# Setup of a macaron block: rotary tables multiplied on GpSimd, and the wait for the binarised weights' store moved behind the first FFN turn

## The diff under test

The four products move from VectorE's list to GpSimd's, behind its memsets and small loads. `neg_sign` no longer has a tile of its own: it lies in `m.xs[:, 1]`, which outlives the setup. The wait for the store's semaphore leaves the end of the setup and becomes the first wait of `LateWeights.vector`, which VectorE calls between its first and second FFN turns. The semaphore is made outside of the setup for that.

```diff
 def setup_phase(...)
-        binary_out = sem("su_binary_out")
         w = sb("su_w", [P, 4, C])
-        positive, neg_sign = sb("su_positive", [P, 4, C]), sb("su_neg_sign", [P, 4, C])
+        positive = sb("su_positive", [P, 4, C])
+        neg_sign = m.xs[:, 1, 0, 1:4 * C + 1].rearrange("p (i o) -> p i o", i=4)
...
         @block.sync
             sp.wait_ge(weights, 1)
             sp.dma_start(binary, neg_sign[:, :, :]).then_inc(binary_out, 16)
             sp.wait_ge(qkv_in, 16 * LAYERS)
-            sp.wait_ge(binary_out, 16)
...
         @block.gpsimd
+            def table(l, k):
+                pool.wait_ge(t_in, 16 * t_total)
+                return nc.gpsimd.tensor_tensor(
+                    m.tab[:, (l * 2 + k) * NT:(l * 2 + k + 1) * NT, :], base[:, k, :, :, :].rearrange("p t q d -> p t (q d)"),
+                    scales[:, k, l, :, :].rearrange("p q d -> p (q d)").unsqueeze(1).broadcast_to([P, NT, 2 * FD]),
+                    ALU.mult)
+
+            for l in range(LAYERS):
+                for k in range(2):
+                    table(l, k).then_inc(tables, 1)
...
         @block.vector
-            def table(l, k):
-                dve.wait_ge(t_in, 16 * t_total)
-                return nc.vector.tensor_tensor(
...
                 norm.vector_slice(dve, n)
                 if n == 3:
                     binarise()
-                if n >= 5:
-                    table((n - 5) // 2, (n - 5) % 2)
                 if n == 6:
                     dve.wait_ge(turned, 1)
                     nc.vector.tensor_copy(neg_sign[:, :, :], m.bank[7][:, :].rearrange("p (i o) -> p i o", i=4)).then_inc(weights, 1)
-            table(1, 1).then_inc(tables, 1)
...
 class LateWeights:
     def vector(self, dve, bank):
         nc, m = self.nc, self.m
+        dve.wait_ge(self.binary_out, 16)
         dve.wait_ge(self.bias_mm, 1)
```

More of the change, by code:

```diff
@@ L202, in _, with setup_phase @@
             norm.vector(dve)
-def setup_phase(nc, m, a, dst, binary, small_in, aw_in, late):
+def setup_phase(nc, m, a, dst, binary, small_in, aw_in, binary_out, late):
     ctx = ExitStack()
@@ L238, in setup_phase @@
         N = B * T // 512
+        t_total = 6 + 1
         @block.sync
@@ L294, in _ @@
             norm.scalar(act)
-        t_total = 6 + 1
         @block.vector
@@ L314, in binarise @@
                 last.then_inc(scaled, 1)
-            def table(l, k):
-                dve.wait_ge(t_in, 16 * t_total)
-                return nc.vector.tensor_tensor(
-                    m.tab[:, (l * 2 + k) * NT:(l * 2 + k + 1) * NT, :], base[:, k, :, :, :].rearrange("p t q d -> p t (q d)"),
-                    scales[:, k, l, :, :].rearrange("p q d -> p (q d)").unsqueeze(1).broadcast_to([P, NT, 2 * FD]),
-                    ALU.mult)
             dve.wait_ge(c_in, 16)
@@ L372, with __init__ @@
 class LateWeights:
-    def __init__(self, nc, m, ctx, small_in):
-        self.nc, self.m, self.small_in = nc, m, small_in
+    def __init__(self, nc, m, ctx, small_in, binary_out):
+        self.nc, self.m, self.small_in, self.binary_out = nc, m, small_in, binary_out
         self.ln_g, self.ln_b = (ctx.enter_context(nc.sbuf_tensor(n, [P, LAYERS], FP32)) for n in ("ln_g", "ln_b"))
@@ L1714, in stream @@
             return m.xs[:, 0, n // 2, 1 + (n % 2) * 512:1 + (n % 2 + 1) * 512]
-        small_in, aw_in = (ctx.enter_context(nc.semaphore(name)) for name in ("small_in", "aw_in"))
-        late = LateWeights(nc, m, ctx, small_in)
-        setup_phase(nc, m, a, stream, binary, small_in, aw_in, late)
+        small_in, aw_in, binary_out = (ctx.enter_context(nc.semaphore(name)) for name in ("small_in", "aw_in", "binary_out"))
+        late = LateWeights(nc, m, ctx, small_in, binary_out)
+        setup_phase(nc, m, a, stream, binary, small_in, aw_in, binary_out, late)
         clear_semaphores(nc, m)
```

## The computation

```python
x = x + 0.5 * ffn(layernorm(x))
x = x + attn(layernorm(x))
x = x + 0.5 * ffn(layernorm(x))

# in each of ffn's two layers: q and k are normalised, scaled per layer, then rotated
q = l2norm(q) * q_scale[l];  k = l2norm(k) * k_scale[l]
q = q * cos * scale + rotate_half(q) * sin * scale
k = k * cos / scale + rotate_half(k) * sin / scale

# attn: every weight matrix (Wq, Wk, Wv, Wp) is replaced by
alpha = mean(abs(W), axis=1, keepdims=True)
W_b = alpha * sign(W)
```

## The kernel as it stood

| | us |
|---|---|
| median of 3 runs | 2430.64 (2428.3 to 2433.9) |
| profiled execution, time | 2429.81 |
| profiled execution, span | 2426.7 |
| VectorE's last setup instruction ends | 40.77 |
| first transfers of the FFN phase issued | 42.34 |
| first matmul of the FFN phase | 45.18 |

### One profiled run, no edit

How to read it: one execution, slowest core, us unless ns; L and a number is a source line. 1 busy time by engine, 2 the same in 40 slices (tenths; PEclk the granted TensorE clock), 3 DMA queues, 4 the chain that set the end, 5 groups by cost and what they waited for, 6 DMA issues and landing times. The chain is left out here.

```text
span 2426.7 us, 49245 instructions
## 1 busy us (share of the span) xinstructions
PE 2271.1 (94%) x17324; PEld 1079.1 (44%) x17324; DVE 1804.3 (74%) x2550; ACT 1503.4 (62%) x1989; POOL 769.7 (32%) x692
## 2 busy tenths in 40 slices
PE   5999999999998879999999999997999999999996
PEld 2555555555555312222222222223555555555553
DVE  4777677777775579989989899925777677677773
ACT  3566666666665517767767677774666666666663
POOL 3534334344341441113112113004434433433430
PEclk8999999999999859999999999998999999999998
DMA  5221111211210260112112112002111111111111
GB/s 142 45 46 35 44 44 36 47 41 38 44 39 14 67 128 19 40 31 53 35 30 54 34 30 55 3 1 49 43 41 41 39 41 41 42 40 41 40 32 35
DMA packets 156696, 104.53 MB, mean 43 GB/s; under 512 B 105270, under 2 KB 132192, under 8 KB 154272
## 3 DMA queue, kind: packets, MB, share of 16 engines
q1 hardware_dynamic: 122016, 72.32, 13.0%
q0 software_dynamic: 32656, 29.30, 5.2%
q10 hardware_dynamic: 1904, 1.31, 0.2%
HBM read 34.68 MB, written 8.65 MB: 18 GB/s over the span
## 5 line engine op out<-in xcount | busy, mean ns | idle before, releaser
L1514 DVE TENSOR_REDUCE att_neg_half<-psum 128x1 f32<-128x512 f32 x1024 | 655.1, 685 | 33.1 <-PE psum L1415 30.9
L1489 ACT ACTIVATE att_probs<-psum 128x1024 f32<-128x1024 f32 x512 | 496.1, 1021 | 245.4 <-PE psum L1438 243.7
L996 POOL TENSOR_TENSOR f_rot<-f_rot 128x1024 f32<-128x1024 f32 x128 | 302.3, 2362 | 556.9 <-DVE f_rot L874 556.9
L869 DVE TENSOR_TENSOR f_rot<-psum,tab 128x1024 f32<-128x1024 f32 x128 | 156.8, 1225 | 269.5 <-ACT f_sq L716 202.3
L1008 POOL TENSOR_TENSOR f_rot<-f_rot,f_rnorm 128x1024 f32<-128x1024 f32 x128 | 243.6, 1903 | 283.8 <-ACT f_rnorm L733 283.8
L1438 PE MATMUL psum<-Q,K 96*128 96x512 bf16 x1024 | 272.6, 389 | 11.5 <-issue 10.9
L531 PE MATMUL psum<-wqkv,f_hT 128*128 128x512 f32 (+1 forms) x512 | 252.4, 616 | 32.7 <-DMA f_hT<-xs 16.7
L1449 PE MATMUL psum<-att_probs,att_vq 128*9 128x512 f32 x2048 | 272.6, 605 | 0.6 <-ACT att_probs L1489 0.6
L1415 PE MATMUL psum<-Km,Qm 32*128 32x512 bf16 x704 | 167.8, 409 | 13.7 <-DVE psum L1546 11.8
L746 ACT ACTIVATE f_rot<-f_rot 128x1024 f32<-128x1024 f32 x128 | 135.3, 1057 | 70.3 <-DVE f_rot L889 69.8
L874 DVE TENSOR_TENSOR f_rot<-psum,tab 128x512 f32<-128x512 f32 x256 | 163.7, 681 | 0.0
(11 more groups left out here) (149 smaller groups left out, 3733.3 us busy)
## 6 DMA issues: line engine op xcount, KB each, us to landing
f_v_mix<-f_v_cur SPq DMA_DIRECT2D x256, 130.0 KB, 2.3
f_qkT<-f_qkT SPq DMA_DIRECT2D x128, 128.0 KB, 2.2
Q<-qk_parts POOLq DMA_DIRECT2D x16, 576.0 KB, 2.3
K<-qk_parts POOLq DMA_DIRECT2D x48, 192.0 KB, 9.0
f_hT<-xs SPq DMA_DIRECT2D x128, 64.0 KB, 2.1
qk_parts<-prj_parts SPq DMA_DIRECT2D x16, 256.0 KB, 4.7
Qm<-qk_parts POOLq DMA_DIRECT2D x40, 64.0 KB, 2.2
Km<-qk_parts POOLq DMA_DIRECT2D x80, 32.0 KB, 2.4
```

What stands on the lines that cost most here:

```text
L869: nc.vector.tensor_tensor(rot[b][:, :].rearrange("p (q h d) -> p q h d", q=2, h=FH), qk, one, ALU.mult)
L996: nc.gpsimd.tensor_tensor(rot[b][:, :], rot[b][:, :], rot2[b % 2][:, :], ALU.add).then_inc(add_done, 1)
L1489: nc.scalar.activation(probs[u % 2][:, 2 * e:2 * e + 2, :], e_slot(e), ACT.Exp, scale=float(DH) ** -0.5).then_inc(e_done, 1)
L1514: last = nc.vector.tensor_reduce(neg_half[:, q.slot(ahead), row, kc:kc + 1], bank[:, :], AX.X, ALU.max, negate=True)
```

## A guess before measuring

VectorE's list of work at the setup's end was taken as the bound: its end moves from 40.77 to 37.5 us, and 2430.6 - 3.3 = 2427.3 us. The prediction was 2427.4 us, range 2424.5 to 2430.5.

## Measured

Change in run time: +0.21%.

The kernel became slower: a median of 2434.4 us (2428.96 to 2443.08, 20 runs) against 2430.77 us before (2424.66 to 2437.37, 20 runs). The ratio is 1.0021 with a 95% interval from 1.0012 to 1.0029, which is 2.9 to 7.0 us; the two medians alone lie 3.6 us apart. The profiled execution took 2439.85 us, with a span of 2438.0 us; it is one of the slower of its kernel, so its whole span is not used for a difference. What the setup did stands in its rows.

The account below looks back on a forecast made before the run.

Parts of the forecast that it names:

- a few tenths: In VectorE's binarising at 26.6 to 29.3 us, sharing with GpSimd's first product may cost a few tenths of a us.
- the 3.3 us that VectorE was to gain: At the setup's end, VectorE without the four rotary products ends at 37.5 instead of 40.77 us, 3.3 us sooner.
- three of VectorE's four products in its list: Late in VectorE's setup list: one product after the slice ending at 36.2 us, two after the last slice.
- The products on GpSimd: In the setup from 26.7 us, four products take 7.6 to 9.4 us, ending at 34.3 to 36.1 us.
- VectorE's end without the products: At the setup's end, the last slice needs the rstd of 36.69 us and runs to about 37.5 us.
- The moved wait for the store: At the setup's end, the weights' store lands at 39.9 us and would be awaited next, so moving its wait is needed.
- The rival in the prediction: GpSimd's setup products take 4.7 us each and end at 45.5 us, giving about 2435.4 us; slower had chance 0.05.

## Afterwards

### Why the prediction was wrong

The prediction said 2427.4 us, with a range up to 2430.5, and slower by over 0.2% had a chance of 0.05. Measured were 2434.4 us, 0.21% slower (0.12 to 0.29%). The kernel is slower beyond the noise and outside the range; whether it is so by more than 0.2% the interval leaves open.

**The main cause.** GpSimd's four rotary products, which read SBUF, ran during VectorE's binarising of the attention weights and stopped it. The binarising behind its reduce took 2.05 us before (27.22 to 29.27) and 8.43 us after (28.63 to 37.06), and the rest of VectorE's setup work stands behind it. That is 6.4 us lost where the move of the products gives VectorE 3.3 back, so the setup ends later, not earlier. With the products alone moved to GpSimd it took 9.65 us and the kernel was slower by 0.28% (0.12 to 0.44%; 1.6 us of its trace are a wait for the weights' store, which nothing hides there). With the whole change, but the products started right behind the binarising, it took 2.05 us again and the slowdown was gone (ratio 0.9991, 0.9978 to 1.0004). With the other half of the change alone, the weights' tile moved and the wait for its store put later, it took 2.05 us too and the time stayed (ratio 1.0000, 0.9987 to 1.0014).

**The step that failed.** The prediction saw that the first product would meet the binarising, at 26.6 to 29.3 us, and priced it as "a few tenths". In its sum even these are missing: the 3.3 us that VectorE was to gain go in whole. Measured, the meeting cost 6.4 us. The small price fits two engines that share a rate, and these two don't: an operation of VectorE of 0.28 us took 2.24 or 2.38 us, because it ended only when the product of 2.33 to 2.78 us on GpSimd had ended. And it is paid again each time. The order of the rows shows it: between two products one waiting operation of VectorE gets its turn, the next product starts, and the next operation waits for that one. The comparison, the two-input operation and two of the four scalings paid so, until GpSimd had no product left. GpSimd pays much less: its four products took 9.88 us beside the binarising and 9.30 us behind it.

That one operation waits for the other's end stands in the Trainium skill, "SBUF — State Buffer", section "Who interferes with whom": VectorE and GpSimd share one pair of SBUF ports as an exclusive lock, for which a VectorE operation with two SBUF inputs contends with a GpSimd one that reads SBUF, as does one in a mode that uses both ports; the one that issues first keeps it for the whole instruction. By that rule the operations that read one tensor out of PSUM, and the reduce, go on undisturbed. The traces agree: the reduce took 0.67 us inside a product and 0.67 without one, copies from PSUM 0.68 and 0.68, while the two-input operation went from 0.69 to 2.71. The comparison and the scalings have one tensor input in SBUF and were held too. The comparison went through 512 elements a partition in 0.42 us, for which the reduce took 0.67, which fits a mode that uses both ports; no row names the mode, so this is argued and not shown.

**What the prediction priced right.** It names three of VectorE's four products in its list; the first ran at 33.93 us, behind an earlier slice, and nothing in the sum hangs on it. The products on GpSimd were put at 7.6 to 9.4 us; 9.30 undisturbed is inside (9.88 beside the binarising is not). VectorE's end without the products was put at 37.5, that is 8.2 us behind the end of the binarising; with the products held back until the binarising was over it was 37.30, 8.15 us behind. That holds with TensorE at its upper clock: with the products left out it was 9.72 us in a trace where the clock was at its lower level for a part of the stretch. The moved wait for the store was also judged rightly. With the weights' tile and the wait moved and nothing else the time stayed (ratio 1.0000), and with the wait left in the setup and the products gone from VectorE the FFN's transfers were issued 3.15 us behind VectorE's end instead of 1.57, 1.6 us of it for the store. With the products held back VectorE ended 3.5 us sooner than before, much as predicted, but GpSimd then ended at 38.54 and was the last, and the transfers followed it after 2.44 us: they came forward by 1.36 us and not by 3.3.

**Where the 7.2 us in the setup come from.** The first FFN transfers were issued at 49.57 instead of 42.34 us. Of these 7.2 us, 1.4 are from before the binarising began (28.04 against 26.62). They are not the products' doing. The variance matmuls of the slice in front of the binarising started 1.4 us late already (24.99 against 23.57 us), after TensorE had waited 0.87 us for a part of the input, and the first product began only at 26.71. The binarising began at 26.5 to 28.3 in the six traces, with and without the products on GpSimd, so this is scatter. From the reduce's start to the end of the binarising it was 9.02 us instead of 2.65, which adds 6.4. From there to VectorE's end it was 10.95 instead of 11.50 us, which takes 0.55 away where the kernel with the products held back has 3.35 less and the prediction 3.3. 1.4 + 6.4 - 0.55 is the 7.2. The missing 2.8 us go with TensorE's clock: with TensorE idle for 9.55 us (2.29 before) the granted clock went from 1.00 to 0.50 (2.4 to 1.2 GHz) at about 33 us, the next two pairs of matmuls took 2.08 and 1.91 us instead of 1.12 and 1.02, and all of TensorE's work from there to the last slice 7.91 us instead of 5.10, which is the 2.8. This is read from the trace and was not isolated by a run. The hold-up may not be its cause, or not alone: the clock fell in both traces with the hold-up, but also in two of the four without it, around waits of TensorE of 2.29 and 3.03 us, and the same stretch was 1.6 and 1.7 us longer there.

**What of it reaches the end.** Without the scatter the trace has 5.8 us more in the setup, and without the clock's part too it has 3.0. The timed executions are 2.9 to 7.0 us slower, which can't tell the two apart. With the products left out altogether, so that the setup has neither their time nor the hold-up, the kernel took 2426.33 us (ratio 0.9985, 0.9971 to 1.0000): that leans to setup time reaching the end in full, and doesn't prove it. The rest of the profiled execution's 11.3 us longer span lies mostly in the attention phase (3.5 us longer), which took 726 to 737 us in the six traces (from its first row transfer to its last output), and the longest is that of the kernel whose products were held back. So this part is not put down to the change.

**The rival in the prediction.** The way to a slower time that the prediction named was that the products on GpSimd take 4.7 us each. Its direction came about but not its mechanism: a product took 2.33 to 2.78 us, GpSimd was done at 36.59, and it was VectorE that was late. That the time came near the 2435.4 us named there is luck.

### What to carry to other kernels

Before moving work to GpSimd's idle time, look at what VectorE does in that window. In these traces, all on fp32, operations of VectorE that read a tensor out of PSUM or reduce ran freely beside GpSimd's products (0.67 to 0.69 us either way). The one with two SBUF inputs, and those that compare or scale a tile from SBUF to SBUF, waited until the product ended, and a row of short ones waited for one long product each. Start the GpSimd work behind such a stretch (one wait was enough here), and price what's left by the engine that then ends last. A gain of 3 us in 2430 also needs more than the runs spent here to be shown in the time: the intervals were 1.7 to 3.2 thousandths wide, and a single trace of the setup scattered by 2 us as well. So compare in the timelines stretches that start at the same operation, as the 8.15 us from the binarising's end to VectorE's end here, and not positions from the span's start.

### What the runs showed that was not expected

- VectorE and GpSimd took turns, one operation each. Four VectorE operations were held up by four products; a scaling of 128x128 elements, 0.28 us alone, took 2.24 and 2.38 us. The operation of 0.69 us lost 2.0 us and those of 0.28 us lost 2.0 and 2.1: each lost most of a product's time, however short it was. Once GpSimd had no product left, the last two scalings took their usual 0.27 us.
- The hold-up ends with the product, whenever the operation began: the comparison took 1.93 us when it began at 27.37 and 0.71 when it began at 28.63, and ended at 29.30 and 29.34.
- A VectorE hold-up of 6.4 us went with 9.55 us without work for TensorE, where it had been 2.29 us, and some 2.8 us more went with its lower clock afterwards. Two traces without the hold-up show the lower clock too, so how much of the 2.8 us the hold-up causes is open.
